# A new order of the attention step, with half of a PSUM copy moved from ScalarE to VectorE

## What was changed

The step is put in a new order on five engines. SyncE issues the context load of pair `p+1` ahead of the mask of pair `p`. TensorE does the output product (`y`) one step later, ahead of the scores, and the projection of pair `p+2` between turning the probabilities and multiplying them by the values. The turned probabilities are handed over in two halves: ScalarE copies chunks 0 to 3, VectorE chunks 4 to 7, between its row maximum and its subtraction. VectorE's rotary product of layer 0 goes from the front of the step to behind the subtraction, its residual addition to the front; ScalarE's copy of layer 1's rotated queries goes behind its probability copy. Statistics and bias follow one step later, and the loops get one step more.

```diff
...
@@ -370,7 +370,7 @@
 
         BEFORE = [dict.fromkeys(names_attn, 0), dict.fromkeys(names_attn, PAIRS)]
         BEFORE[1].update(small_in=160, w_turned=5, attn_ready=1, cleared=CLEARED,
-                         k_blocks=2 * PAIRS, v_blocks=2 * PAIRS,
+                         k_blocks=2 * PAIRS, v_blocks=2 * PAIRS, p_turned=2 * PAIRS,
                          ctx0=8 * PAIRS, ctx1=8 * PAIRS, keep0=8 * PAIRS, keep1=8 * PAIRS)
         names_sparse = ["w_turned", "w_hi", "w_lo", "w_down", "router_in", "stats_done",
                         "x_norm", "x_turned", "x_t", "logits", "exp", "rt", "rows",  "scattered0",
@@ -424,12 +424,12 @@
             per_pair = ROW_BLOCKS // PAIRS
 
             def step(p):
+                if p.has(1):
+                    q = p.parity(1)
+                    need(eng, s["turned_in"], p.n(), had["turned_in"])
+                    eng.dma_start(ctx_in[q], ctx_dram[bass.ds(p.times(P, 1), P), :]).then_inc(s[f"ctx{q}"], 16)
                 if not p.has():
                     return
-
-                need(eng, s["turned_in"], p.n(-1), had["turned_in"])
-                eng.dma_start(ctx_in[p.parity()], ctx_dram[bass.ds(p.times(P), P), :])\
-                   .then_inc(s[f"ctx{p.parity()}"], 16)
                 need(eng, s["masked"], p.n(-1), had["masked"])
                 keep = s[f"keep{p.parity()}"]
                 if L == 0:
@@ -443,7 +443,7 @@
                         eng.dma_start(keep_in[p.parity()][S * h:S * h + S],
                                       keep1_dram[bass.ds(p.times(P), P), :].rearrange("(b q) k -> q b k", b=2))\
                            .then_inc(keep, 16)
-            run_steps(eng, step, 0, 4, 59, PAIRS - 1, PAIRS)
+            run_steps(eng, step, -1, 4, 59, PAIRS - 1, PAIRS)
 
         def stage_jobs(L):
 
@@ -622,10 +622,10 @@
             eng.wait_ge(s["attn_ready"], had["attn_ready"] + 1)
 
             def step(p):
-                if p.has(-2):
-                    need(eng, s["x_mid"], p.n(-1), had["x_mid"])
+                if p.has(-3):
+                    need(eng, s["x_mid"], p.n(-2), had["x_mid"])
                     need(eng, s["k_blocks"], p.times(2, 2) if p.has(1) else 2 * PAIRS, had["k_blocks"])
-                    row = x_res[:, bass.ds(p.n(-2), 1), :].squeeze(1)
+                    row = x_res[:, bass.ds(p.n(-3), 1), :].squeeze(1)
                     g.tensor_tensor(row, row, bias_o[:], ALU.add).then_inc(s["x_new"], 1)
                 if p.has(2):
                     par = p.parity()
@@ -640,13 +640,13 @@
                          .then_inc(s["qk_rot"], 1)
                     need(eng, s["qk_rot"], p.n(3), had["qk_rot"])
                     need(eng, s["qk"], p.n(1), had["qk"])
-                    need(eng, s["x_new"], p.n(-1), had["x_new"])
+                    need(eng, s["x_new"], p.n(-2), had["x_new"])
                     for b in range(2):
                         g.tensor_tensor(k_blocks[par][:, b],
                                         qk_rot[par][:, 1, S * b:S * b + S].unsqueeze(1).to_broadcast([P, HP, S]),
                                         half_mask[:].unsqueeze(2).to_broadcast([P, HP, S]), ALU.mult)\
                          .then_inc(s["k_blocks"], 1)
-            run_steps(eng, step, -2, 4, 59, PAIRS + 1, PAIRS)
+            run_steps(eng, step, -2, 4, 59, PAIRS + 2, PAIRS)
 
         def dense_pool(eng, m):
             g = nc.gpsimd
@@ -832,14 +832,9 @@
                     need(eng, s["k_blocks"], p.times(2, 1), had["k_blocks"])
                     need(eng, s["masked"], p.n(1), had["masked"])
                     need(eng, s["shifted"], p.n(), had["shifted"])
-                if p.has(2):
-                    need(eng, s["xc_t"], p.n(3), had["xc_t"])
-                    freed = "rot_terms" if L == 0 else "qk_rot"
-                    need(eng, s[freed], p.n(2), had[freed])
-                    for j in range(4 if L == 0 else 2):
-                        mm = t.matmul(ps_b[:, P * j:P * j + P], wqk[:, j, :], xc_t[par][:, j % 2, :],
-                                      start=True, stop=True)
-                    mm.then_inc(s["projected"], 1)
+                if p.has(-3):
+                    need(eng, s["heads_t"], p.n(-2), had["heads_t"])
+                    t.matmul(ps_d[:, P:2 * P], heads_t, wo[:], start=True, stop=True).then_inc(s["y"], 1)
                 if p.has():
                     scores_of(par)
                 if p.has(1):
@@ -867,28 +862,37 @@
                 if p.has(-1):
                     need(eng, s["exp"], p.n(), had["exp"])
                     need(eng, s["probs_t"], p.n(-1), had["probs_t"])
+                    need(eng, s["probs_late"], p.n(-1), had["probs_late"])
                     flat = scores[p.parity(-1)].rearrange("p r k -> p (r k)")
                     for c in range(HP):
                         mm = t.transpose(ps_t[:, P * c:P * c + P], flat[:, P * c:P * c + P], ident[:])
-                    mm.then_inc(s["p_turned"], 1)
-                if p.has(-2):
-                    need(eng, s["heads_t"], p.n(-1), had["heads_t"])
-                    t.matmul(ps_d[:, P:2 * P], heads_t, wo[:], start=True, stop=True).then_inc(s["y"], 1)
+                        if c % 4 == 3:
+                            mm.then_inc(s["p_turned"], 1)
+                if p.has(2):
+                    need(eng, s["xc_t"], p.n(3), had["xc_t"])
+                    freed = "rot_terms" if L == 0 else "qk_rot"
+                    need(eng, s[freed], p.n(2), had[freed])
+                    for j in range(4 if L == 0 else 2):
+                        mm = t.matmul(ps_b[:, P * j:P * j + P], wqk[:, j, :], xc_t[par][:, j % 2, :],
+                                      start=True, stop=True)
+                    mm.then_inc(s["projected"], 1)
                 if p.has(-1):
                     q = p.parity(-1)
-                    need(eng, s["probs_t"], p.n(), had["probs_t"])
                     need(eng, s["v_blocks"], p.times(2), had["v_blocks"])
                     if p.has(3):
                         need(eng, s["xc_t"], p.n(4), had["xc_t"])
                     else:
                         need(eng, s["heads_out"], p.n(-1), had["heads_out"])
                     for c in range(HP):
+                        if c % 4 == 0:
+                            copied = ("probs_t", "probs_late")[c // 4]
+                            need(eng, s[copied], p.n(), had[copied])
                         for b in range(2):
                             rows = slice(S * b, S * b + S)
                             mm = t.matmul(ps_a[rows, V_COLS * c:V_COLS * c + V_COLS], probs_t[:, c, rows],
                                           v_blocks[q][:, c, b, :], start=True, stop=True)
                     mm.then_inc(s["pv"], 1)
-            run_steps(eng, step, -3, 4, 59, PAIRS + 1, PAIRS)
+            run_steps(eng, step, -3, 4, 59, PAIRS + 2, PAIRS)
 
         def moe_pe_setup(eng, L, m):
             t = nc.tensor
@@ -1246,11 +1250,6 @@
                         rows = slice(S * j, S * j + S)
                         a.copy(v_blocks[par][rows, :, :, HD * j:HD * j + HD], ps_c[rows, 0:P].rearrange("p (b c d) -> p c b d", b=2, c=HP))\
                          .then_inc(s["v_blocks"], 1)
-                if L == 1 and p.has(2):
-                    need(eng, s["projected"], p.n(3), had["projected"])
-                    need(eng, s["qk"], p.n(1), had["qk"])
-                    need(eng, s["k_blocks"], p.times(2, 1), had["k_blocks"])
-                    a.copy(qk_rot[par].rearrange("p q t -> p (q t)"), ps_b[:, 0:2 * P]).then_inc(s["qk_rot"], 1)
                 if p.has(-2):
                     need(eng, s["heads_turned"], p.n(-1), had["heads_turned"])
                     need(eng, s["y"], p.n(-2), had["y"])
@@ -1260,9 +1259,14 @@
                     need(eng, s["v_projected"], p.n(2), had["v_projected"])
                     a.copy(xc_t[p.parity(3)].rearrange("p a b -> p (a b)"), ps_a[:, 0:2 * P]).then_inc(s["xc_t"], 1)
                 if p.has(-1):
-                    need(eng, s["p_turned"], p.n(), had["p_turned"])
                     need(eng, s["pv"], p.n(-1), had["pv"])
-                    a.copy(probs_t.rearrange("p a b -> p (a b)"), ps_t[:]).then_inc(s["probs_t"], 1)
+                    need(eng, s["p_turned"], p.times(2, -1, 1), had["p_turned"])
+                    a.copy(probs_t[:, 0:4].rearrange("p a b -> p (a b)"), ps_t[:, 0:512]).then_inc(s["probs_t"], 1)
+                if L == 1 and p.has(2):
+                    need(eng, s["projected"], p.n(3), had["projected"])
+                    need(eng, s["qk"], p.n(1), had["qk"])
+                    need(eng, s["k_blocks"], p.times(2, 1), had["k_blocks"])
+                    a.copy(qk_rot[par].rearrange("p q t -> p (q t)"), ps_b[:, 0:2 * P]).then_inc(s["qk_rot"], 1)
                 if p.has():
                     need(eng, s["shifted"], p.n(1), had["shifted"])
                     flat = scores[par].rearrange("p r k -> p (r k)")
```

(38 more changed lines are left out.)

## What the kernel has to compute

```python
# layer 0 (layer 1: no bias on q, k, v, no rotary, mask per key, other scale)
q = rotary(heads(layernorm(x) @ Wq.T + bq))
k = rotary(heads(ctx @ Wk.T + bk))
v = heads(ctx @ Wv.T + bv)
scores = einsum('bhqd,bhkd->bhqk', q, k) / sqrt(HEAD_DIM)
scores = where(mask == 0, -1e9, scores)          # and causal
probs = softmax(scores, axis=-1)
x = x + tanh(g) * (einsum('bhqk,bhkd->bhqd', probs, v) @ Wo.T + bo)
x = x + tanh(g2) * moe(layernorm(x))
```

## Baseline

| | |
|---|---|
| time, median of 3 runs | 2604.8 us (2600.6 to 2605.06) |
| the profiled execution | 2607.2 us, its span 2605.5 us |
| busy share: PE, PEld, DVE, ACT, POOL | 82%, 62%, 63%, 37%, 43% |
| PE busy from 300 to 400 us (layer 0's attention) | 80.18%, granted clock 1.00 |
| DVE, ACT, POOL busy in the same stretch | 66.06%, 45.11%, 55.51% |
| PE busy from 1700 to 1800 us (layer 1's attention) | 80.72%, granted clock 0.97 |
| two steps of layer 0, from row maximum to row maximum (313.45 to 327.23) | 13.78 us |
| two steps of layer 1, from turned input to turned input (1712.00 to 1724.66) | 12.66 us |
| small operations of DVE: normalisation L1531, statistics L1546, mask L1553 / L1555 | 0.34, 0.29, 0.29 / 0.21 us |
| PE: scores L820 and L824, y product L876 | 0.41 and 1.03, 0.39 us |

### One profiled run, no edit

One profiled execution on the slowest core, in us unless ns is written; L12 is line 12 of the kernel. 1 busy time (PEld: TensorE's weight loads), 2 busy tenths in 40 slices (PEclk: granted clock), 3 DMA queues, 4 the chain that ended last, 5 costly groups with the idle time before them and its releaser, 6 DMA issues.

```text
span 2605.5 us, 57055 instructions
## 1 busy us (share of the span) xinstructions
PE 2129.2 (82%) x16622; PEld 1617.4 (62%) x16623; DVE 1643.0 (63%) x4656; ACT 962.9 (37%) x1862; POOL 1116.2 (43%) x1440
## 2 busy tenths in 40 slices
PE   4788888766999989999999878888874079999991
PEld 3555555555666669996666555555564057788881
DVE  5566666688788766658888755555566245544445
ACT  3344444411222234442222255555541034444440
POOL 2455555400777600007666123333320766753330
PEclk8899999977999999999999999999985589999995
DMA  7122222101656654435766530000000111211117
GB/s 193 50 59 55 57 58 54 36 1 45 172 171 169 173 147 162 160 131 166 166 168 163 148 90 20 20 20 20 20 10 4 52 55 59 61 53 44 44 43 199
DMA packets 258098, 229.31 MB, mean 88 GB/s; under 512 B 56058, under 2 KB 195268, under 8 KB 257988
## 3 DMA queue, kind: packets, MB, share of 16 engines
q1 hardware_dynamic: 236996, 184.85, 26.1%
q0 software_dynamic: 20992, 43.10, 5.5%
HBM read 149.04 MB, written 78.78 MB: 87 GB/s over the span
## 4 chain that ended last, share of the span: by engine, by line
PE 61%; DMA 12%; DVE 9%; issue 8%; SPq 4%; ACT 3%; POOL 2%; DVEq 1%; POOLq 0%; ACTq 0%
PE ps_c L1037 8%; DMA arena<-in_ctx_dram 5%; PE ps_b L1200 5%; PE ps_a L888 3%; PE ps_s L824 3%; ACT arena L1265 3%; PE ps_t L872 3%; PE ps_b L840 3%; PE ps_a L1194 3%; DMA stage<-token_weights 2%; DVE arena L1537 2%; PE ps_s L1053 2%; PE ps_s L935 1%; PE ps_s L934 1%; PE ps_t L936 1%
## 5 line engine op out<-in xcount | busy, mean ns | idle before, releaser
L678 POOL DMA_INDIRECT xs_norm<-routed_results,wqk x192 | 191.8, 999 | 348.7 <-DMA routed_results<-xs_norm 264.3
L645 POOL TENSOR_TENSOR arena<-arena,half_mask 128x512 f32<-128x512 f32 x256 | 261.5, 1043 | 45.6 <-ACT arena L1253 31.7
L1037 PE MATMUL ps_c<-arena,down 128*128 128x512 f32 x528 | 270.9, 596 | 10.4 <-DVE arena L1829 10.4
L667 POOL DMA_INDIRECT routed_rows<-xs_norm,wqk x192 | 196.7, 1025 | 190.4 <-DVE wqk L1743 128.5
L629 POOL TENSOR_TENSOR x_res<-x_res,bias_o 128x128 f32 (+1 forms) x128 | 60.4, 472 | 441.6 <-DVE x_res L1543 441.6
L1527 DVE TENSOR_REDUCE arena<-ps_s 128x16 f32<-128x1024 f32 x128 | 156.7, 1225 | 136.1 <-PE ps_s L824 136.1
L888 PE MATMUL ps_a<-arena 128*64 128x18 f32 x4096 | 145.5, 214 | 117.5 <-ACT arena L1265 117.5
L888 PEld LDWEIGHTS ps_a<-arena 128*64 128x64 f32 x4096 | 133.6, 140 | 141.5 <-ACT arena L1265 107.1
L1321 ACT ACTIVATE arena<-ps_s 128x512 f32<-128x512 f32 x176 | 105.1, 597 | 303.1 <-PE ps_t L936 297.3
L1829 DVE TENSOR_TENSOR arena<-arena,stage 128x512 f32<-128x512 f32 x256 | 175.3, 685 | 25.0 <-DMA stage<-token_weights 25.0
L2091 DVE TENSOR_TENSOR arena<-ps_t,arena 128x512 f32<-128x512 f32 x144 | 99.6, 692 | 113.3 <-ACT arena L1393 113.2
(11 more groups left out here) (364 smaller groups left out, 5507.8 us busy)
## 6 DMA issues: line engine op xcount, KB each, us to landing
stage<-token_weights SPq DMA_DIRECT2D x512, 128.0 KB
routed_rows<-filler SPq DMA_DIRECT2D x64, 256.0 KB, 2.3
xs_norm<-routed_rows SPq DMA_DIRECT2D x64, 256.0 KB, 2.9
routed_results<-xs_norm SPq DMA_DIRECT2D x64, 256.0 KB, 2.0
expert_rows<-filler SPq DMA_DIRECT2D x8, 1161.0 KB, 11.6
arena<-expert_rows SPq DMA_DIRECT2D x144, 64.5 KB
arena<-in_ctx_dram SPq DMA_DIRECT2D x128, 64.0 KB, 2.4
arena<-expert_results SPq DMA_DIRECT2D x16, 512.0 KB, 5.5
```

Of the source, the lines that this page charges most:

```text
L645: g.tensor_tensor(k_blocks[par][:, b], qk_rot[par][:, 1, S * b:S * b + S].unsqueeze(1).to_broadcast([P, HP, S]), half_mask[:].unsqueeze(2) ...
L667: eng.indirect_dma_start(sent_dram, bass.IndirectOffsetOnAxis(ap=row_of[:, n, k:k + 1], axis=0), xs_norm[:, n, :], None).then_inc(m["sent" ...
L678: eng.indirect_dma_start(xs_norm[:, TOP0 * r + k, :], None, back_dram, bass.IndirectOffsetOnAxis(ap=row_of[:, n, k:k + 1], axis=0))\
L1037: t_.matmul(y_ps[:], down[:, c, :], hidden[c % HBUFS], start=(c == 0), stop=(c == C - 1))\
```

## Timing with the edit

Change in run time: +1.0%.

The changed kernel takes 2629.19 us (median of 10 runs, 2621.29 to 2639.89) against 2603.7 us of the kernel before (10 runs, 2594.95 to 2611.57): a ratio of 1.0104, 95% interval 1.0083 to 1.0124. It is slower by 1.0%; 2559 was forecast.

The account below looks back on a forecast made before the run. Prediction: a two-step ring through the context load bound both attention stages; with the load earlier, a chain inside one step binds. 64 x 0.25 + 64 x 0.45, about 45 us less, gave 2559 us, between 2522 and 2598.

Parts of the forecast that it names:

- a ring through the context load: Both attention stages, before: a two-step ring, longest link the context load (3.06 us layer 0, 1.95 layer 1); 6.9 and 6.35 us per step.
- The new chain: Inside one attention step, maximum through half copy, subtraction and mask to scores: binds next, about 6.65 us layer 0, 5.9 layer 1.
- the half copy, estimated at 0.6: VectorE's copy of half the turned probabilities, between maximum and subtraction: 0.6 us, from half of a subtraction of twice the size.
- The prediction's own way to the other side: Half copy and handovers half a microsecond longer in either layer: layer 0 7.2 us, layer 1 6.4, 2625 us; slower had chance 0.11.
- a shorter mask: Layer 1's chain: mask shorter than layer 0's and no rotary product there, so about 5.9 us per step; mask not sized separately.

## Review

### Why the forecast of 2559 us was wrong

**The main cause.** The new order puts the mask that TensorE needs for its next scores at the end of a long chain on VectorE (maximum, wait for the transposes, half copy, subtraction, in layer 0 the rotary product, statistics, mask). TensorE waits for it in nearly every step: 1.3 us in layer 0, 1.2 or 1.9 us in layer 1. The forecast had this chain in its sum, but not two costs at its end: the mask is held up by GpSimd, and TensorE's clock falls after some of the waits. With both taken out (GpSimd made to wait for the mask, six matmuls that nothing reads put into TensorE's wait) the kernel took 2552.68 us, 0.9855 of the kernel before, where as it stands it takes 1.0104. With nothing changed but the mask's place, directly behind the row maximum, the new order took 2474.88 us, 4.35% less than the kernel before (0.9565).

**What bound the kernel before: right.** The forecast had a ring through the context load at 6.9 and 6.35 us per step; the traced means were 7.06 and 6.45. The load issued one step earlier, and nothing else, gave a ratio of 0.9726, some 70 us less. The rest of the change took that away and more.

**The new chain and its length: right in layer 0, a little short in layer 1.** Layer 0 was summed to 6.65 us (its terms add up to 6.70) and its undisturbed steps take 6.60 to 6.66; the half copy, estimated at 0.6, took 0.69. That it fits so well is in part luck: from the maximum to the end of the mask the traced step took 4.75 us where 5.2 had been summed, from there through the y product and the scores to the next maximum 1.90 where 1.5 had been. Layer 1 was summed to 5.9, and its undisturbed steps take 6.08. The prediction's own way to the other side, half a microsecond more for the half copy and its handovers, did not come.

**The step that failed: the mask's price in layer 1.** It stood in the sum as "a shorter mask", from the 0.21 us that it takes in the kernel before, where the mask ran while GpSimd was not yet at its key blocks. In the new order it falls among them: in every second step it takes 1.04 us, and the steps at the high clock alternate between 6.76 and 6.08. With GpSimd made to wait for the mask, all masks took 0.21 us and the time fell by 1.3% (from a ratio of 1.0104 to 0.9972). The Trainium skill's page "SBUF — State Buffer", section "Who interferes with whom", says that VectorE and GpSimd share one pair of SBUF ports, and that of a one-input VectorE operation in a two-port mode and a GpSimd operation the one that issues first holds the pair for its whole instruction while the other is blocked. The trace agrees: the held mask ended at 1722.97, GpSimd's key blocks at 1722.88. No run shows in which mode the mask ran.

**The step that was missing: TensorE's clock.** The sum took all matmuls at the high level. After waits of 1.1 to 1.9 us the clock fell to the low level, with slow score matmuls in 20 of layer 1's steps and in 9 of layer 0's (granted clock 0.50 in the step from 1705.80); most such steps take about 8 us. Six matmuls that nothing reads, put into the wait, kept the clock at 1.00 in both layers, and the time fell by 1.8% (from 1.0104 to 0.9921). The kernel before has 4 and 8 such steps; with the same matmuls it lost nearly all of them, but its mean steps stayed as they were (7.03 and 6.44 us), so the gain was seen with the new order alone. The Trainium skill's page "TensorE: Matmul & The Clock Gate", section "HAM oscillation — how this bites in real kernels", tells of a kernel whose clock falls again at every wait for data. The trace agrees in kind, but only a part of the waits does it here, and none of them is longer than 1.9 us.

**The sum with both.** Against 6.65 and 5.9 us the traced steps took 6.77 and 6.97: 64 x 0.12 + 64 x 1.07 = 76 us more than forecast. Two things go the other way: the steps before were longer than the forecast took them (17 us), and the stretches outside the two attentions took 7 us less than before. That leaves 52 us, where the traced execution, 2614.26 us, is 55 above the forecast. The median is 15 us above the traced execution, and what the other runs lost more was not seen. With GpSimd behind the mask and the wait filled, the ratio was 0.9855, near the 0.9824 of the forecast. That, too, is in part luck: by the traces layer 0 then gained 0.39 us per step where 0.25 was forecast, layer 1 0.30 where 0.45 was.

### What to carry to other kernels

When a transfer leaves the critical ring, look for the last operation that the bottleneck engine will then wait for, and ask whether it has to stand where it stands: here a mask of 0.2 us that needs nothing from the half copy, the subtraction or the statistics ahead of it cost more by its place than the early load gave (ratios to the kernel before: 1.0104, 0.9565 with the mask moved, 0.9726 with the early load alone). A duration read from the old order holds only as long as the operation keeps its neighbours: check what GpSimd does at the time to which a VectorE operation on SBUF moves. And when TensorE gets one long wait in each step, count steps at the low clock, not only the wait.

### What was unexpected of the hardware

- A 128x128 mask operation on VectorE takes 0.21 us, or 1.04 us when it starts just behind the start of a GpSimd operation of about 1.02 us. Less than a tenth of a microsecond in its start decides: in the changed kernel a mask that started 1.09 us after GpSimd's two operations had begun took 1.04, and masks that started 0.92 or 1.00 us after took 0.21.
- In layer 0 the mask has another form with two inputs; moved ahead of the half copy, where GpSimd's key blocks run, it took some 0.33 and 0.57 us in turn, against 0.27 or 0.28 in nearly all steps of the changed kernel.
- The granted clock fell after waits of only 1.1 to 1.9 us, and six added matmuls per step made the kernel some 48 us faster.
- Six matmuls added to the attention of the kernel before slowed layer 1's experts, far behind and unchanged, by 16 us at the same clock: 51 pauses of about 0.3 us in TensorE, where the kernel before has 2. Their cause stays unexplained.
